# Causal latent attention with a binary-weight MLP: maxima products given in turn with score products, heads in another order

## The chip, the cores and the metric

The kernel runs on the 8 cores of one Trainium2 chip, each with its own share of the work and no exchange between them. The metric is device time in microseconds, that of the slowest core.

## What is computed

The input x has 4 sequences of 1024 tokens with 128 channels. A pre-norm attention layer with 16 heads is followed by a pre-norm MLP whose weights are +1 or -1. Queries, keys and values of 8 channels a head are lifted to 32 latent channels; queries and keys are rotated by position, and the queries are projected once more.

```python
qkv = layernorm(x) @ c_attn_w.T + c_attn_b          # 16 heads of 8 channels
q_lat, k_lat, v_lat = q @ q2l_w.T + q2l_b, k @ kv2l_w.T + kv2l_b, v @ kv2l_w.T + kv2l_b
q_for_k = rotated(q_lat) @ wqk_w.T + wqk_b
att = einsum('bhql,bhkl->bhqk', q_for_k, rotated(k_lat)) * 32 ** -0.5
att = softmax(where(causal, att, -inf))
y = (einsum('bhqk,bhkl->bhql', att, v_lat) @ l2o_w.T + l2o_b) @ cproj_w.T + cproj_b
x = x + y
h = concatenate([layernorm(x), -layernorm(x)])
h = relu(s0 * h @ sign(k0)) * 2; h = relu(s1 * h @ sign(k1)) * 2
x = x + s2 * h @ sign(k2)
```

## The kernel before, in words

Two cores share a sequence: each has every second token as a query (NQ = 512) and all 1024 as keys. The 16 heads form NG = 4 groups of HG = 4. A head has 32 latent channels, so the four heads of a group lie on the 128 partitions one above the other, and a product over one head's channels uses 32 of TensorE's 128 rows: row group 0, 1, 2 or 3, by the head. `rows(tile, h, columns)` takes head h's partitions of a tile.

The softmax is shifted by each query's largest score, found first with 16-bit operands:

- **Maxima steps** `B:g:half:k`. Job k of group g and query half is one head `h` and one or two pieces of up to 512 keys; `JOBS[g][half][k]` holds it, and the heads go round in the order of `HEADS`. A piece is a product of 128 queries with its keys (line 540), followed, where it reaches the diagonal, by a product of 256 columns that adds the mask (line 543). The product goes to one of three banks of PSUM (`JOB_BANKS`, 4 to 6). VectorE reduces each with a maximum (line 895) and counts `max_taken`, which frees the bank. A job waits for what its bank held last (`JOB_BEFORE`, `job_left`), which may also be a step of another kind.
- **Score steps** `S:i:n:hp`. Item i is a group and a query half (`ITEMS`), n a duo of two key tiles, hp the pair of heads (2hp, 2hp+1). For each key tile three products per head (high and low parts of queries and keys, line 573) and one or two that add the shift and the mask (line 579) go to the head's own bank; the two heads take turns, so products come in pairs on two row groups. Then ScalarE takes the exponential of both banks (line 769). There are two pairs of banks: a score step waits for the exponential two steps back.
- **Value steps** `V:i:n` (line 595) multiply a duo's exponentials of four heads by the values, on all 128 rows.
- R, M: the maxima of a group are joined (line 900) and turned (line 554) for the shift. L, W, Q, K, J, U make queries, keys and values; F folds the output weights (F:1 makes `b_y`, lines 613 and 915); E turns results; X is the MLP.

The order of all this is written out by hand in `ORDER`, one list of steps that each engine goes through, doing its part of each in this order. TensorE's part waits at a step for its semaphores and so holds back all steps behind it. The counts `job_filled` and `scored` tell VectorE and ScalarE how far TensorE is.

Of the kernel before, what the change touches and what calls it, by code (L numbers as in the profile page):

```python
# [11 lines left out]
P = 128  # L12
B, T, C = 4, 1024, 128
# [4 lines left out]
HG = P // L  # L18
# [8 lines left out]
SPAN = P * SHARE  # L27
F = 512
FC = F // P
DMA = 16  # L30
# [61 lines left out]
    return [(h, piece) for piece in pieces for h in HEADS]  # L92


HEADS = (2, 0, 3, 1)
JOBS = [[max_jobs(g, half) for half in range(2)] for g in range(NG)]
W_COLS = [[slice(0, HALF), slice(HALF, NQ)]] + [[slice(0, NQ)]] * (NG - 1)
MLP_STEPS = ("turn_y", "project", "turn_xn", "layer0", "layer1", "layer1_end", "layer2")


# [30 lines left out]
STEPS = schedule()  # L131
# [17 lines left out]
for _step, _n in JOB_NO.items():  # L149
    _here = STEPS.index(_step)  # L150
    if _step[0] in "BM" or _here > STEPS.index(("S", 0, 0, 0)):
        _banks = JOB_BANKS if any(s[0] == "B" for s in STEPS[_here:]) else LATE_BANKS
    else:
        _banks = FIRST_BANKS
    _free = [b for b in _banks if LAST_JOB.get(b, "-")[0] != "W" or STEPS.index(("Q", *LAST_JOB[b][1:])) < _here]
    _bank = min(_free, key=lambda b: JOB_NO[LAST_JOB[b]] if b in LAST_JOB else -1)
    JOB_BANK[_step], JOB_BEFORE[_step] = _bank, LAST_JOB.get(_bank)
    LAST_JOB[_bank] = _step

HALVES_DONE = (1, 0)  # L160

# [13 lines left out]
def build(nc, d):  # L175
    with ExitStack() as ctx:
# [129 lines left out]
        def of_half(sems, half):  # L306

            return sems[half if len(sems) > 1 else 0]
# [137 lines left out]
        def _(pe):  # L446
# [11 lines left out]
            def rows(tile, h, columns):  # L458

                return tile[h * L:(h + 1) * L, columns]  # L460

            pe.wait_ge(warm_set, 1)
            warm_up(WARM_UP[0])

            for step in STEPS:
                what = step[0]
                if step in JOB_NO:
                    if JOB_BEFORE[step]:
                        pe.wait_ge(*job_left(JOB_BEFORE[step]))
                    job = bank[JOB_BANK[step]]  # L470
# [53 lines left out]
                elif what == "U":  # L524
# [2 lines left out]
                        last = nc.tensor.matmul(job[:, t * P:(t + 1) * P], xt[n][:, t * P:(t + 1) * P], w_qkv[:, 2 * C:3 * C],  # L527
                                                start=True, stop=True)
                    last.then_inc(job_filled, 1)
                elif what == "B":  # L530
                    g, half, k = step[1:]
                    h, pieces = JOBS[g][half][k]
                    if k == 0:
                        pe.wait_ge(mask_in, DMA)
                        for chunk in range(half + 1):
                            pe.wait_ge(k_hi_kept[g][chunk], 1)
                        pe.wait_ge(of_half(q_hi_kept[g], half), 1)
                    place = 0
                    for i, k0, w in pieces:
                        last = nc.tensor.matmul(job[:, place:place + w], rows(q_hi[g], h, slice(i * P, (i + 1) * P)),  # L540
                                                rows(k_hi[g], h, slice(k0, k0 + w)), start=True, stop=True, skip_group_check=True)
                        if k0 + w == (i + 1) * SPAN:
                            last = nc.tensor.matmul(job[:, place + w - SPAN:place + w], rows(u_b, h, slice(0, P)), rows(w_b, h, slice(0, SPAN)),  # L543
                                                    start=False, stop=True, skip_group_check=True)
                        place += w
                    last.then_inc(job_filled, 1)
                elif what == "M":
                    g, half = step[1:]
                    for n in range(half, 2 if g else half + 1):
# [6 lines left out]
                elif what == "S":  # L556
# [9 lines left out]
                        wait_banks(S_BANKS[hp])  # L566
                    wait(pe, exp_done, m - len(S_BANKS) + 1)
                    heads = (2 * hp, 2 * hp + 1)
                    for j, q0, w, diagonal, place in DUOS[half][n]:
                        keys, queries = slice(j * P, (j + 1) * P), slice(q0, q0 + w)  # L570
                        for keys_of, queries_of in ((k_hi, q_hi), (k_hi, q_lo), (k_lo, q_hi)):
                            for h, b in zip(heads, S_BANKS[hp]):
                                nc.tensor.matmul(bank[b][:, place:place + w], rows(keys_of[g], h, keys), rows(queries_of[g], h, queries),  # L573
                                                 start=keys_of is k_hi and queries_of is q_hi, stop=False, skip_group_check=True)
                        pieces = ((s_mask, 0, OWN), (s_ones, OWN, w)) if diagonal else ((s_ones, 0, w),)
                        for weights, start, end in pieces:
                            if end > start:
                                for h, b in zip(heads, S_BANKS[hp]):
                                    last = nc.tensor.matmul(bank[b][:, place + start:place + end], rows(weights, h, slice(0, P)),  # L579
                                                            rows(shift[:, g, :], h, slice(q0 + start, q0 + end)), start=False, stop=True,  # L580
                                                            skip_group_check=True)
                    last.then_inc(scored, 1)
                elif what == "V":
                    i, n = step[1:]
                    g, half = ITEMS[i]
# [508 lines left out]
```

## Time and profile before

| | before |
|---|---|
| three timed runs | 133.87, 134.59, 146.41 us, median 134.59 |
| span of the profiled execution, slowest core | 132.1 us |
| spans of the eight cores | 128.7 to 132.1 us |
| TensorE, VectorE, ScalarE, GpSimd busy | 93, 63, 55, 45% |

The profiled execution has its span alone, from the first to the last instruction, 132.1 us; no time around it is given. The timed runs include what lies around the span. The run of 146.41 us stands apart from the other two, which are 0.7 us apart.

### The profile page before, as it was taken

What the parts mean: (1) busy time and instruction counts of PE and PEld (TensorE: products, weight loads), DVE (VectorE), ACT (ScalarE), POOL (GpSimd) and SP (SyncE); (2) the same over time, 40 slices, a digit from 0 to 9 for tenths busy, and PEclk for the clock granted to TensorE, in tenths of its full rate; (3) what the DMA queues carried; (4) which work ended last, traced back from release to release, by engine and by line L of the source; (5) the groups of instructions that cost most, each with busy time, mean ns of one, the idle gap of its engine ahead of it and who ended that gap; (6) DMA issues with size and microseconds to landing.
All of it is one profiled execution on the core that took longest, in us unless ns stands there. A gap on an engine that the chain in (4) does not pass through costs nothing.

```text
span 132.1 us, 4034 instructions; the slowest of 8 cores (128.7 to 132.1 us)
## 1 busy us (share of the span) xinstructions
PE 123.3 (93%) x1702; PEld 81.5 (62%) x1702; DVE 82.9 (63%) x182; ACT 72.7 (55%) x121; POOL 60.0 (45%) x64
## 2 busy tenths in 40 slices
PE   6999997999999999999999798999999999789891
PEld 2446654362224678766578476867768787579780
DVE  0562678957799737986488769957743423465521
ACT  0413765146772535993789738635868769422320
POOL 8440499979999998370398930005000002011000
PEclk9999998656885569999999999999999999999999
DMA  4896006988100000000000000000000000000101
GB/s 114 164 303 202 2 0 90 233 243 293 42 0 2 5 0 2 5 0 5 0 5 0 5 0 5 0 5 0 5 0 5 5 5 0 2 5 0 40 0 40
DMA packets 3793, 6.05 MB, mean 46 GB/s; under 512 B 416, under 2 KB 2336, under 8 KB 3776
## 3 DMA queue, kind: packets, MB, share of 16 engines
q1 hardware_dynamic: 3008, 4.72, 12.9%
q10 hardware_dynamic: 768, 1.08, 3.0%
q8 instruction: 13, 0.21, 0.7%
q14 instruction: 4, 0.03, 0.1%
HBM read 4.37 MB, written 0.26 MB: 35 GB/s over the span
## 4 chain that ended last, share of the span: by engine, by line
PE 81%; DVE 10%; ACT 5%; issue 2%; ACTq 0%; DVEq 0%
PE psum L573 13%; PE psum L595 12%; PE psum L540 10%; PE psum L673 5%; PE psum L450 5%; PE psum L506 5%; PE psum L579 4%; PE psum L513 4%; DVE row_max L895 3%; DVE part_max L895 3%; ACT probs L769 3%; PE psum L696 3%; PE psum L502 3%; PE psum L543 3%; PE psum L527 2%
## 5 line engine op out<-in xcount | busy, mean ns | idle before, releaser
L769 ACT ACTIVATE probs<-psum 128x896 f32<-128x896 f32 (+2 forms) x48 | 36.8, 810 | 15.7 <-PE psum L579 12.6
L895 DVE TENSOR_REDUCE row_max<-psum 128x1 bf16<-128x512 f32 (+2 forms) x52 | 30.5, 645 | 6.3 <-PE psum L543 6.3
L540 PE MATMUL psum<-k_hi,q_hi 32*128 32x512 f16 (+1 forms) x96 | 28.1, 374 | 1.6 <-DVE row_max L895 0.6
L895 DVE TENSOR_REDUCE part_max<-psum 128x1 bf16<-128x512 f32 x32 | 20.8, 688 | 7.1 <-PE psum L540 7.0
L573 PE MATMUL psum<-q_hi,k_hi 32*128 32x256 f16 (+1 forms) x192 | 24.3, 250 | 0.6 <-ACT probs L769 0.5
L573 PE MATMUL psum<-q_lo,k_hi 32*128 32x256 f16 (+1 forms) x192 | 24.1, 247 | 0.0
L573 PE MATMUL psum<-q_hi,k_lo 32*128 32x256 f16 (+1 forms) x192 | 23.9, 247 | 0.0
L579 PE MATMUL psum<-shift,pack_masks 32*128 32x64 bf16 (+3 forms) x288 | 23.7, 219 | 0.0
L595 PE MATMUL psum<-probs,vg 128*32 128x256 f32 (+3 forms) x384 | 18.1, 329 | 0.0
L540 PEld LDWEIGHTS psum<-k_hi,q_hi 32*128 32x128 f16 x96 | 8.0, 93 | 13.6 <-DVE row_max L895 6.9
L579 PEld LDWEIGHTS psum<-shift,pack_masks 32*128 32x128 bf16 x288 | 14.7, 96 | 0.7
L595 PEld LDWEIGHTS psum<-probs,vg 128*32 128x32 f32 x384 | 10.9, 109 | 6.2 <-issue 1.3
L543 PE MATMUL psum<-pack_masks 32*128 32x256 bf16 x64 | 14.6, 283 | 0.0
L390 POOL TENSOR_SCALAR rstd<-mv 128x4 f32<-128x4 f32 (+1 forms) x4 | 0.9, 233 | 28.5 <-DVE mv L810 25.4
L573 PEld LDWEIGHTS psum<-q_hi,k_hi 32*128 32x128 f16 x192 | 9.9, 93 | 4.2 <-ACT probs L769 2.4
L573 PEld LDWEIGHTS psum<-q_hi,k_lo 32*128 32x128 f16 x192 | 10.4, 95 | 0.3
L414 POOL TENSOR_TENSOR rope1k<-rope1k,cos_sin 128x512 f32<-128x512 f32 x6 | 7.6, 1268 | 6.2 <-ACT rope1k L733 6.1
L573 PEld LDWEIGHTS psum<-q_lo,k_hi 32*128 32x128 f16 x192 | 10.2, 95 | 0.2
L450 PE MATMUL psum<-warm 128*128 128x512 bf16 x24 | 7.6, 460 | 1.2 <-DVE warm L813 1.2
L414 POOL TENSOR_TENSOR rope0k<-rope0k,cos_sin 128x512 f32<-128x512 f32 x6 | 7.7, 1294 | 1.1 <-ACT rope0k L733 1.1
L506 PE MATMUL psum<-in_parts,lat_w 128*128 128x512 f16 x18 | 7.8, 512 | 0.0
L440 POOL TENSOR_TENSOR x_own<-x_own,b_out 128x128 f32<-128x128 f32 x4 | 1.7, 457 | 13.1 <-DVE b_out L928 13.1
(125 smaller groups left out, 214.0 us busy)
## 6 DMA issues: line engine op xcount, KB each, us to landing
in_parts<-qk_parts SPq DMA_DIRECT2D x6, 192.0 KB, 4.2
cos_sin<-in_cos_sin SPq DMA_DIRECT2D x2, 512.0 KB, 10.0
pack_out<-in_out_w SPq DMA_DIRECT2D x1, 642.5 KB, 6.9
row_max<-in_row_max SPq DMA_DIRECT2D x4, 128.0 KB, 4.3
pack_proj<-in_proj ACTq DMA_DIRECT2D x1, 449.5 KB, 10.1
pack_bits<-in_bits SPq DMA_DIRECT2D x1, 448.0 KB, 7.5
x_keys<-in_x_keys ACTq DMA_DIRECT2D x2, 128.0 KB, 4.6
x_keys<-in_x_keys SPq DMA_DIRECT2D x2, 128.0 KB, 3.7
```

The costliest lines, as they stand in the source:

```text
L414: nc.gpsimd.tensor_tensor(shaped(part, tile), shaped(part, tile), table(part, kind), ALU.mult).then_inc(term[(g, part)][kind], 1)
L450: nc.tensor.matmul(bank[WARM_BANK], warm[:, 0:P], warm[:, :], start=True, stop=True)
L506: last = nc.tensor.matmul(job[:, :], lat_w[:, w, :], in_parts[g][:, cols], start=True, stop=True)
L513: nc.tensor.matmul(job[:, 0:cols.stop - cols.start], wqk[:, :], rope[g % 2]["q"][0][:, cols], start=True, stop=True).then_inc(job_filled, 1)
L540: last = nc.tensor.matmul(job[:, place:place + w], rows(q_hi[g], h, slice(i * P, (i + 1) * P)), rows(k_hi[g], h, slice(k0, k0 + w)), start ...
L543: last = nc.tensor.matmul(job[:, place + w - SPAN:place + w], rows(u_b, h, slice(0, P)), rows(w_b, h, slice(0, SPAN)), start=False, stop=T ...
L573: nc.tensor.matmul(bank[b][:, place:place + w], rows(keys_of[g], h, keys), rows(queries_of[g], h, queries), start=keys_of is k_hi and quer ...
L579: last = nc.tensor.matmul(bank[b][:, place + start:place + end], rows(weights, h, slice(0, P)), rows(shift[:, g, :], h, slice(q0 + start, ...
L595: last = nc.tensor.matmul(bank[Y_BANK][h * L:(h + 1) * L, q0 - half * HALF:HALF], vg[:, j, g * HG + h, :], probs[DUO_NO[step] % RING][:, h ...
L673: last = nc.tensor.matmul(bank[L1_BANKS[m][group]][:, at:at + HALF], w1[:, e, f * P:(f + 1) * P], part[:, e, :], start=e == 0 and s == 0, ...
L769: nc.scalar.activation(probs[duo % RING][:, 2 * hp:2 * hp + 2, 0:w], psum[:, S_BANKS[hp][0]:S_BANKS[hp][1] + 1, 0:w], ACT.Exp, scale=SCALE ...
L895: nc.vector.tensor_reduce(to, source, AX.X, ALU.max).then_inc(max_taken, 1)
```

## The change

`HEADS` becomes (2, 3, 0, 1), so jobs 4m and 4m+1 are heads 2 and 3, and jobs 4m+2 and 4m+3 heads 0 and 1. The order of steps is kept. A maxima step that is the first or second step right behind a score step, and whose head is on the row groups which the score step doesn't use, becomes a rider of that score step: its products are given to TensorE in turn with the score products, as a count of columns says that its row group is free. By the list these are 11 steps of 84. The waits of a rider are given with its first product. The signal `scored` is given by the last score product, ahead of what is left of the riders.

```diff
-HEADS = (2, 0, 3, 1)
+HEADS = (2, 3, 0, 1)
+RIDERS = 2
+START_COLS = 5
+def beside(step):
+    at = STEPS.index(step) + 1
+    riders = []
+    for other in STEPS[at:at + RIDERS]:
+        if other[0] != "B" or JOBS[other[1]][other[2]][other[3]][0] // 2 == step[3]:
+            break
+        riders.append(other)
+    return riders
+BESIDE = {step: beside(step) for step in EXP_NO}
+RIDING = {rider for riders in BESIDE.values() for rider in riders}
...
+            def maxima(step):
+                g, half, k = step[1:]
+                h, pieces = JOBS[g][half][k]
+                if JOB_BEFORE[step]:
+                    pe.wait_ge(*job_left(JOB_BEFORE[step]))
...
+                for i, k0, w in pieces:
+                    masked, end = k0 + w == (i + 1) * SPAN, (i, k0, w) == pieces[-1]
+                    last = nc.tensor.matmul(job[:, place:place + w], rows(q_hi[g], h, slice(i * P, (i + 1) * P)),
+                                            rows(k_hi[g], h, slice(k0, k0 + w)), start=True, stop=True, skip_group_check=True)
+                    if end and not masked:
+                        last.then_inc(job_filled, 1)
+                    yield w
+                    if masked:
...
+                        yield SPAN
+                    place += w
...
+                if what == "B":
+                    if step not in RIDING:
+                        for _ in maxima(step):
+                            pass
+                    continue
...
+                    riders = [(JOBS[r[1]][r[2]][r[3]][0], maxima(r)) for r in BESIDE[step]]
+                    row_free = [0] * HG
+                    run = 0
+                    def ride(now):
+                        for h, products in list(riders):
+                            if now + START_COLS < row_free[h] or next(p for at, p in riders if at == h) is not products:
+                                continue
+                            width = next(products, None)
+                            if width is None:
+                                riders.remove((h, products))
+                            else:
+                                row_free[h] = max(row_free[h], now) + width + START_COLS
...
                             for h, b in zip(heads, S_BANKS[hp]):
                                 nc.tensor.matmul(bank[b][:, place:place + w], rows(keys_of[g], h, keys), rows(queries_of[g], h, queries),
                                                  start=keys_of is k_hi and queries_of is q_hi, stop=False, skip_group_check=True)
+                            run += w + START_COLS
+                            ride(run)
...
-                    last.then_inc(scored, 1)
+                                if (j, end) == (DUOS[half][n][1][0], w):
+                                    last.then_inc(scored, 1)
+                                run += end - start + START_COLS
+                                ride(run)
+                    while riders:
+                        ride(max(row_free))
```

TensorE in the program of before, from the last maxima job ahead of S:1:0:1 (B:1:1:10) to B:1:1:11 behind it. L540 and L543 are maxima products and their masks, L573 and L579 score products, x2 one for each head of the pair; `k_hi1` is group 1's, `k_hi0` group 0's.

```order
L540 MATMUL psum<-k_hi1,q_hi1 128x512
L543 MATMUL psum<-pack_masks 128x256
L573 MATMUL psum<-q_hi0,k_hi0 128x256 x2
L573 MATMUL psum<-q_lo0,k_hi0 128x256 x2
L573 MATMUL psum<-q_hi0,k_lo0 128x256 x2
L579 MATMUL psum<-shift,pack_masks 128x256 x2
L573 MATMUL psum<-q_hi0,k_hi0 128x256 x2
L573 MATMUL psum<-q_lo0,k_hi0 128x256 x2
L573 MATMUL psum<-q_hi0,k_lo0 128x256 x2
L579 MATMUL psum<-shift,pack_masks 128x256 x2
L540 MATMUL psum<-k_hi1,q_hi1 128x512
L543 MATMUL psum<-pack_masks 128x256
```

The same place in the changed program, where these lines are L495, L501, L622 and L630.

```order
L495 MATMUL psum<-k_hi1,q_hi1 128x512
L501 MATMUL psum<-pack_masks 128x256
L622 MATMUL psum<-q_hi0,k_hi0 128x256 x2
L495 MATMUL psum<-k_hi1,q_hi1 128x512
L622 MATMUL psum<-q_lo0,k_hi0 128x256 x2
L622 MATMUL psum<-q_hi0,k_lo0 128x256 x2
L501 MATMUL psum<-pack_masks 128x256
L630 MATMUL psum<-shift,pack_masks 128x256 x2
L622 MATMUL psum<-q_hi0,k_hi0 128x256 x2
```

B:1:1:11 moved from behind the eighth pair of S:1:0:1 to behind its first, with its wait for the bank that B:1:1:8 held, and its mask to behind the third pair.

TensorE in the program of before at S:1:3:0, a short score step, with B:2:1:4 ahead of it and B:2:1:5 behind it.

```order
L540 MATMUL psum<-k_hi2,q_hi2 128x512
L573 MATMUL psum<-q_hi0,k_hi0 128x128 x2
L573 MATMUL psum<-q_lo0,k_hi0 128x128 x2
L573 MATMUL psum<-q_hi0,k_lo0 128x128 x2
L579 MATMUL psum<-shift,pack_masks 128x64 x4
L573 MATMUL psum<-q_hi0,k_hi0 128x64 x2
L573 MATMUL psum<-q_lo0,k_hi0 128x64 x2
L573 MATMUL psum<-q_hi0,k_lo0 128x64 x2
L579 MATMUL psum<-shift,pack_masks 128x64 x2
L540 MATMUL psum<-k_hi2,q_hi2 128x512
L573 MATMUL psum<-q_hi0,k_hi0 128x128 x2
```

And in the changed program.

```order
L495 MATMUL psum<-k_hi2,q_hi2 128x512
L622 MATMUL psum<-q_hi0,k_hi0 128x128 x2
L495 MATMUL psum<-k_hi2,q_hi2 128x512
L622 MATMUL psum<-q_lo0,k_hi0 128x128 x2
L622 MATMUL psum<-q_hi0,k_lo0 128x128 x2
L630 MATMUL psum<-shift,pack_masks 128x64 x4
```

B:2:1:5 moved to behind the first pair of S:1:3:0, with its wait for the bank that F:1 held; it was on head 0 and is on head 3.

## Rows read from the trace of the kernel before

**Rows 1.** The page: busy times; clock by stretch (PE, PEld, DVE, ACT, POOL, clock); cores.

```profile
PE 123.3 (93%) x1702; PEld 81.5 (62%) x1702; DVE 82.9 (63%) x182; ACT 72.7 (55%) x121; POOL 60.0 (45%) x64
...
PE 81%; DVE 10%; ACT 5%; issue 2%; ACTq 0%; DVEq 0%
...
40.00:45.00 5.00, 4.89 (x51) 2.91 (x49) 4.27 (x9) 1.74 (x3) 4.80 (x4) 0.50 0.01 2
core 1: 132.1 us, clock 0.924
core 5: 128.7 us, clock 0.952
```

**Rows 2.** In order of time, S:1:0:0 to S:1:1:0: start, duration, engine, line.

```profile
51.58 0.27 PE L573 MATMUL psum<-q_hi,k_hi 32*128 32x256 f16 x2
51.59 0.38 PE L540 MATMUL psum<-k_hi,q_hi 32*128 32x512 f16 x1
...
51.86 0.38 PE L540 MATMUL psum<-k_hi,q_hi 32*128 32x512 f16 x1
51.91 0.27 PE L579 MATMUL psum<-shift,pack_masks 32*128 32x256 bf16 x2
51.93 0.27 PE L573 MATMUL psum<-q_hi,k_hi 32*128 32x256 f16 x1
...
52.27 4.28 DVE L895 TENSOR_REDUCE row_max<-psum 128x1 bf16<-128x512 f32 x7 [0.46 <-PE psum L543]
...
53.02 0.38 PE L540 MATMUL psum<-k_hi,q_hi 32*128 32x512 f16 x1
...
53.66 1.93 ACT L769 ACTIVATE probs<-psum 128x1024 f32<-128x1024 f32 x2
```

**Rows 3.** S:1:1:1, whose two heads start apart, and its exponential.

```profile
54.82 0.28 PE L573 MATMUL psum<-q_hi,k_hi 32*128 32x256 f16 x1
...
55.26 0.29 PE L573 MATMUL psum<-q_hi,k_hi 32*128 32x256 f16 x2
...
56.32 1.02 ACT L769 ACTIVATE probs<-psum 128x1024 f32<-128x1024 f32 x1 [0.21 <-PE psum L579]
```

**Rows 4.** S:1:3:0 and what follows up to M:2:1; in brackets idle time and its end.

```profile
61.48 0.23 PE L573 MATMUL psum<-q_hi,k_hi 32*128 32x128 f16 x2
61.52 0.16 DVE L915 TENSOR_TENSOR b_y<-psum,pack_out 128x1 f32<-128x1 f32 x1 [1.20 <-PE psum L613]
61.83 0.38 PE L540 MATMUL psum<-k_hi,q_hi 32*128 32x512 f16 x1
62.20 1.12 PE L513 MATMUL psum<-rope1q,pack_wqk 128*128 128x512 f32 x2
...
70.02 3.09 DVE L895 TENSOR_REDUCE row_max<-psum 128x1 bf16<-128x512 f32 x5 [0.41 <-PE psum L543]
74.14 0.27 PE L554 MATMUL psum<-pack_masks,row_max 128*128 128x128 bf16 x2 [0.80 <-DVE row_max L900]
```

**Rows 5.** From B:3:1:6 to the value products V:3:0.

```profile
79.82 0.39 PE L540 MATMUL psum<-k_hi,q_hi 32*128 32x512 f16 x1 [0.16 <-DVE part_max L895]
81.81 4.45 DVE L895 TENSOR_REDUCE row_max<-psum 128x1 bf16<-128x512 f32 x7
...
85.17 0.28 PE L540 MATMUL psum<-k_hi,q_hi 32*128 32x256 f16 x1
...
85.70 3.02 PE L595 MATMUL psum<-probs,vg 128*32 128x256 f32 x64
```

**Rows 6.** S:4:0:0, B:1:0:0 and the score steps behind them.

```profile
89.61 0.28 PE L573 MATMUL psum<-q_hi,k_hi 32*128 32x256 f16 x2
90.07 0.39 PE L540 MATMUL psum<-k_hi,q_hi 32*128 32x512 f16 x1
90.76 1.94 ACT L769 ACTIVATE probs<-psum 128x1024 f32<-128x1024 f32 x2 [1.40 <-PE psum L579]
91.84 0.28 PE L573 MATMUL psum<-q_hi,k_hi 32*128 32x256 f16 x2
```

More of the change, by code:

```diff
@@ L460, in rows @@
                 return tile[h * L:(h + 1) * L, columns]
+            def maxima(step):
[3 more added lines that the diff above has]
+                    pe.wait_ge(*job_left(JOB_BEFORE[step]))
+                job = bank[JOB_BANK[step]]
+                if k == 0:
+                    pe.wait_ge(mask_in, DMA)
+                    for chunk in range(half + 1):
+                        pe.wait_ge(k_hi_kept[g][chunk], 1)
+                    pe.wait_ge(of_half(q_hi_kept[g], half), 1)
+                place = 0
+                for i, k0, w in pieces:
[6 more added lines that the diff above has]
+                    if masked:
+                        last = nc.tensor.matmul(job[:, place + w - SPAN:place + w], rows(u_b, h, slice(0, P)), rows(w_b, h, slice(0, SPAN)),
+                                                start=False, stop=True, skip_group_check=True)
+                        if end:
+                            last.then_inc(job_filled, 1)
+                        yield SPAN
+                    place += w
             pe.wait_ge(warm_set, 1)
@@ L529, in _ @@
                     last.then_inc(job_filled, 1)
[L530 to L546, printed above, removed]
                 elif what == "M":
```

## The prediction

> **What bounds the kernel now.** I read the page's busy times and its chain first [rows 1]. TensorE is busy 123.3 of 132.1 us, and the chain that ended last is 81% TensorE. But "busy" counts a stretch as soon as one product is in the array, and score and maxima products use only 32 of the 128 rows each. So the question is what lies beside what. For that I went to TensorE's rows in order of time.
>
> In rows 2 the score products of one step come in pairs (two heads, two row groups), 0.11 us from pair to pair (the fifth at 51.58, the eighth at 51.91), and these are the last four of the eight pairs of S:1:0:0. The step is followed in the program by three maxima products, B:1:1:8 to 10. The first of them (head 2) starts at 51.59, beside the fifth pair and ahead of three pairs that stand before it in the program; the second product of this kind starts at 51.86. Two products beside a score pair are thus already what this kernel gets, without being written that way: **a product on free row groups starts some three pairs early**. Only a wait of TensorE's queue keeps it back: B:1:1:11 starts at 53.02, because its bank is free only when VectorE has reduced B:1:1:8 (seven reductions from 52.27 in 4.28 us, 0.61 us each, the first done at 52.88 [rows 2]).
>
> Then I asked which engine ends the waits. From 52.3 to 57.1 and from 80.6 to 86.9 VectorE runs reductions back to back [rows 2, 5], seven and more in one row; from 61 to 74 TensorE leads (VectorE waits 0.41 us for it at 70.02 [rows 4]); from 90 to 97 exponentials and score products wait for each other in turn [rows 6].
>
> **What the change does, counted.** A maxima product rides only if it is the first or second step right behind a score step and its head is on the other two row groups. By the list of steps these are 11 of 84 products. They are B:1:1:11, B:1:1:15, B:2:1:5, B:3:1:1, B:3:1:15, B:1:0:0, B:1:0:1, B:3:0:0, B:2:0:3, B:3:0:2 and B:3:0:3. The others stand where they stood, on another head in half of the cases. No instruction is added or removed, and banks are dealt out as before. A rider now stands behind the first pair of its score step, and so does its wait for its bank: if VectorE is late, the other seven pairs wait too, and with them the exponential and everything behind it on TensorE.
>
> *What is taken off TensorE.* The riders' columns: two products of 512 without a mask (B:2:1:5, B:3:1:1), two tails of 4x256 with their masks (B:1:1:15, B:3:1:15), and seven of 512 with a mask of 256: 2x512+2x1024+7x768 = 8448 columns. At 0.11 us for 256 [rows 2] that is 3.6 us, the most that riding could save if none of it lay beside other work today. But B:1:0:0, the best case for the change, starts at 90.07, beside the fifth of eight pairs [rows 6]; and the score step two further on, S:4:1:0, starts at 91.84, once the first exponential from 90.76 has ended (0.97 us for each of the two) and not when TensorE is ready, which has given sixteen pairs by 89.61+16x0.11 = 91.4. So this saves nothing there. B:3:0:3, B:2:0:3 and B:3:0:2 stand ahead of value products that need all rows and that start after a score step which itself waited for an exponential: nothing either. I take 0 for these, 0.1 us as the upper end each.
>
> *Where riders wait.* Four of the eleven have a bank that is freed late.
> 1. B:1:1:11 in S:1:0:1. The first pair goes at 51.93, then TensorE stands until 52.9 and the last seven pairs go from 53.02 to 53.02+7x0.11 = 53.8, where before the step's last products were done when B:1:1:11 started, at about 53.05: 0.7 us later. The exponential of this step started only at 53.66, behind a copy on ScalarE [rows 2]; now it starts near 53.95, 0.3 us later. S:1:1:0 starts near 53.8 rather than 53.30, its exponential 0.3 us later. VectorE has reductions in hand until 54.7 and doesn't notice much.
> 2. B:1:1:15 in S:1:1:1. Its bank waits for the reduction of B:1:1:12, the fifth of the row, done at 52.27+5x0.61 = 55.33. First pair near 54.95, the other seven from 55.4, done at 56.15. Before, the second head of this step was itself late (its first product at 55.26, the first head's at 54.82 [rows 3]), as B:1:1:14 sat on its row group; the new order of heads takes that away. The end was 56.13 then; the exponential started at 56.32 and now at about 56.4. So of places 1 and 2 together **0.05 us** is left, and 0 to 0.3 is the range.
> 3. B:2:1:5 in S:1:3:0. Its bank is freed by VectorE's b_y, which starts at 61.52 and takes 0.16: 61.68 [rows 4]. The score step starts at 61.48 and is short (768 columns a head, 0.33 us). Now the first pair goes at 61.48, the rider at about 61.78, and the last 640 columns end at 61.78+0.27 = 62.05 rather than 61.82. The rider is on head 3, whose scores follow, so S:1:3:1 and then W:3:0 are as late: 62.45 rather than 62.20, **0.25 us**. Behind it TensorE leads up to 70: W:3:0 starts with no idle time ahead of it, and VectorE waits for a maxima product at 70.02 and then runs five reductions into the wait of 0.80 us at 74.14 [rows 4]. So this carries through to 74, over the next stretch of TensorE to 79.8, and into VectorE's run there, hence to the end. The lower end is 0, if something in between was about to wait anyway; the upper 0.3.
> 4. B:3:1:15 in S:3:3:1. Its bank waits for B:3:1:12, the fifth of VectorE's seven from 81.81 (0.64 each): 84.99. Before, its product started at 85.17, behind that release. The rider goes at the same time, with the other pairs of its short step (640 columns, 0.27 us) beside its own 1024 columns (0.44 us), so these still end last, at 85.6, and the value products start at 85.70 as before [rows 5]: 0.
>
> *Heads.* The new order puts B:3:1:6 on head 0, just ahead of S:3:1:0 on heads 0 and 1. Before, both started at 79.82 [rows 5]; now head 0's scores start 0.21 us later, and the exponential of 80.97 with them. The reductions from 80.6 to 86.9 aren't touched, and these end the stretch: 0. B:3:1:5 goes to head 3 behind S:3:0:1 and holds the value products back by up to its own 0.22 us; TensorE waited 0.16 us for VectorE right after [rows 5], which takes most of it: 0. B:2:1:13 and B:1:1:14 leave the row groups of the following scores, which wait for exponentials. I take 0 for all, -0.2 to +0.3 as bounds.
>
> **The sum** is 0.05 + 0.25 + 0 + 0 = +0.3 us on a span of 132.1 us, from 0 - 0.2 - 0.3 = -0.5 to 0.3 + 0.3 + 0.3 = +0.9. The three timed runs before have a median of 134.59 us, 2.5 us above the profiled span; I take that difference as unchanged. Forecast: 134.59 + 0.3 = 134.9. The two close runs before, 133.87 and 134.59, are 0.7 us apart, so such a change can't be seen; 2% of this kernel, 2.7 us, is about what a measurement tells from no change.
>
> **A rule that speaks for the change.** In rows 2 a maxima product starts ahead of three pairs of score products that stand before it. The Trainium skill (TensorE: Matmul & The Clock Gate, Part 3, "The mechanism") says that products start and end strictly in program order, and that only weight loads are pulled ahead. By that rule a product behind a score step could start at its last pair at the earliest, and writing it between the pairs would be the only way to get three row groups at work. This case's starts at 51.59 and 90.07 speak against it.
>
> **Rivals.**
> - *The riders were in the way after all* (the starts in the records are not the products' true ones, and products do run in written order). Then up to 3.6 us go, of which the stretches led by VectorE keep the part of B:1:1:11, B:1:1:15 and B:3:1:15 (2816 columns, 1.2 us): -2.4 us, 132.2. Against it are the starts just named and that score steps on the free head start at 51.93, one head alone. Chance 0.05.
> - *Small gains win*: places 3 and 1 cost nothing, 0.1 us for each of the half-0 riders and an earlier start of the reductions behind B:3:0:0 come through: -0.2 to -1.2, say -0.6: 134.0. Chance 0.2.
> - *Slower: the moved wait is paid in full.* The mechanism is one: VectorE's release, met with one pair given instead of eight. Prices are 0.7 (place 1), 0.35 (2, from 54.95 to 55.33 and the 0.1 to the next pair taken off), 0.25 (3) and up to 0.2 (4), together 1.5 us if nothing behind them had slack; the point from which it decides is that the exponential of the stalled step is the next thing its successor waits for. With ScalarE at 55% and a copy ahead of it at place 1 I don't expect it. 136.1. Chance 0.15.
> - *The change doesn't do what it says*: 73 of 84 products don't ride, and the eleven end at the times they had. 134.6, within 0.1. Chance 0.2, beside the forecast's 0.35.
> - *The clock.* From 40 to 45 us the profiled core was granted 0.50 of TensorE's clock, which is 1.2 GHz, and the cores' spans go with their mean clocks, 132.1 us with 0.924 and 128.7 us with 0.952 [rows 1]. That stretch lies before the first rider, but a core that draws another clock there moves some 3 us either way. Chance 0.05.
>
> **Chances and range.** Within 2% hold the forecast, the small gains, the paid waits, and no effect: 0.9. Faster by over 2%: 0.05 (part of the first rival, part of the clock); slower: 0.05. Range: from 133.2 (small gains to -1.2 and the spread of the runs) to 136.2 (waits paid in full).
>
> **What would show it.** Right: B:1:1:11's product stands near 52.95 with seven score pairs behind it; a hole of 0.9 us between the first and second pair of that step; the exponential behind it 0.3 us later; a hole of about 0.2 us near 61.6 between pairs; value products at 85.7 and the exponentials from 90 to 97 at unchanged distances. Wrong would be: the span shorter by over 1 us with score pairs and riders closer together than three to a 0.11 us step; holes of 0.3 us and more that reach the end; or a step elsewhere that now waits for a row group.

## The result, and the profile after

| | before | changed |
|---|---|---|
| timed runs, median | 134.30 us (8 runs) | 135.24 us (8 runs) |
| ratio, 95% interval | | 1.0099 [1.0059, 1.0139] |
| span of the profiled execution, slowest core | 132.1 us | 134.4 us |

The changed kernel is slower by 1.0%, some 1.3 us, with 0.8 and 1.9 us as the ends of the interval. The ratio leaves out one slow run of each kernel, of 146.41 and 137.00 us; it compares means, and the medians are only 0.94 us apart, since two of the runs that it counts took over 136.4 us (the last section comes back to these). The forecast was no change that can be told, with +0.3 us as its sum. The time, 135.24 us, lies in the range of 133.2 to 136.2, nearer to the forecast of 134.9 than to the 136.1 of the rival that had the moved waits paid in full. But the change can be told: the interval lies clear of 1.

The page after, answering to [rows 1], with the slowest core and the one that was granted most of its clock:

```profile
PE 124.3 (93%) x1702; PEld 81.9 (61%) x1702; DVE 83.1 (62%) x182; ACT 72.7 (54%) x121; POOL 59.8 (44%) x64
PE 80%; DVE 12%; ACT 4%; issue 1%; ACTq 0%; DVEq 0%
core 6: 134.4 us, clock 0.937
core 4: 128.6 us, clock 0.973
```

Spans of cores are of little use here: they differ by 5.8 us in one execution, by the clock that each was granted before 50 us and, on core 6, by 1.6 us of a late fall of the clock (last section). But the starts of value products, read on each core, give stretches that repeat: most to 0.01 or 0.02 us from core to core and from run to run, while a core now and then is 0.1 to 0.3 us off, in the first stretch, in that to V:2:1 or in that to V:4:0. Each number is the median over the eight cores, of the differences of two starts in TensorE's rows. `V:0:0` to `V:7:0` is 62.09 us before and 63.28 us after, +1.19 us, most of the 1.3. What the new order of heads does ahead of V:0:0 can't be read so: V:0:0 starts anywhere from 45.3 to 50.2 us in the changed kernel, by the clock granted until then. e1 to e4, e10 and e11 were timed against the kernel before, and a ratio is given where it came out; the others rest on the stretches alone.

| stretch, us | before | changed | heads alone (e1) | riders alone (e2) | e3 | e4 | e12 | e9 |
|---|---|---|---|---|---|---|---|---|
| V:0:0 to V:1:0 | 8.58 | 8.77 | 8.43 | 8.78 | 8.43 | 8.77 | 8.77 | 8.77 |
| to V:1:2 | 4.98 | 5.17 | 5.17 | 4.97 | 5.17 | 5.17 | 5.17 | 5.17 |
| to V:2:0 | 8.80 | 8.81 | 8.81 | 8.87 | 8.81 | 8.81 | 8.81 | 8.81 |
| to V:2:1 | 2.83 | 2.95 | 3.16 | 2.76 | 2.95 | 3.16 | 2.94 | 2.95 |
| to V:2:3 | 3.41 | 3.62 | 3.63 | 3.80 | 3.63 | 3.63 | 3.63 | 3.63 |
| to V:3:0 | 7.21 | 7.44 | 7.66 | 6.91 | 7.66 | 7.44 | 7.66 | 7.44 |
| to V:4:0 | 11.04 | 11.29 | 11.05 | 11.29 | 11.28 | 11.05 | 11.04 | 11.10 |
| to V:4:2 | 3.85 | 3.92 | 3.86 | 3.88 | 3.92 | 3.86 | 3.86 | 3.92 |
| to V:5:0 | 4.24 | 4.14 | 4.24 | 4.14 | 4.14 | 4.24 | 4.24 | 4.14 |

The two last stretches, to V:6:0 and V:7:0, are 4.64 and 2.50 or 2.51 everywhere.

### The profile page after: what moved, and what is told of

Same layout as the page of the kernel before. It is cut to its first block, busy times and chain, and to the rows that moved or that the text cites. A ratio compares the mean times of both kernels' runs of the same rounds, so it can differ in the third digit from the quotient of the medians.

```text
span 134.4 us, 4034 instructions; the slowest of 8 cores (128.6 to 134.4 us)
## 1 busy us (share of the span) xinstructions
PE 124.3 (93%) x1702; PEld 81.9 (61%) x1702; DVE 83.1 (62%) x182; ACT 72.7 (54%) x121; POOL 59.8 (44%) x64
## 4 chain that ended last, share of the span: by engine, by line
PE 80%; DVE 12%; ACT 4%; issue 1%; ACTq 0%; DVEq 0%
PE psum L622 14%; PE psum L651 13%; PE psum L495 9%; PE psum L468 7%; PE psum L729 5%; PE psum L630 5%; DVE row_max L951 4%; DVE part_max L951 4%; PE psum L501 3%; PE psum L752 3%; PE psum L564 3%; PE psum L553 3%; PE psum L557 3%; ACT probs L825 2%; PE psum L659 2%; PE psum L578 1%
## 5 line engine op out<-in xcount | busy, mean ns | idle before, releaser
L495 PE MATMUL psum<-k_hi,q_hi 32*128 32x512 f16 (+1 forms) x96 | 26.0, 369 | 2.3 <-DVE row_max L951 1.5
L622 PE MATMUL psum<-q_hi,k_hi 32*128 32x256 f16 (+1 forms) x192 | 23.3, 252 | 1.2 <-ACT probs L825 1.2
L622 PE MATMUL psum<-q_lo,k_hi 32*128 32x256 f16 (+1 forms) x192 | 23.2, 249 | 0.0
L622 PE MATMUL psum<-q_hi,k_lo 32*128 32x256 f16 (+1 forms) x192 | 23.1, 249 | 0.0
L630 PE MATMUL psum<-shift,pack_masks 32*128 32x64 bf16 (+3 forms) x288 | 23.0, 221 | 0.0
L651 PE MATMUL psum<-probs,vg 128*32 128x256 f32 (+3 forms) x384 | 19.1, 341 | 0.0
L495 PEld LDWEIGHTS psum<-k_hi,q_hi 32*128 32x128 f16 x96 | 7.6, 93 | 13.7 <-DVE row_max L951 7.2
L630 PEld LDWEIGHTS psum<-shift,pack_masks 32*128 32x128 bf16 x288 | 14.4, 97 | 0.8
L501 PE MATMUL psum<-pack_masks 32*128 32x256 bf16 x64 | 13.4, 284 | 0.0
L622 PEld LDWEIGHTS psum<-q_hi,k_hi 32*128 32x128 f16 x192 | 9.7, 93 | 4.5 <-ACT probs L825 2.9
L468 PE MATMUL psum<-warm 128*128 128x512 bf16 x24 | 9.5, 554 | 1.2 <-DVE warm L869 1.2
L622 PEld LDWEIGHTS psum<-q_hi,k_lo 32*128 32x128 f16 x192 | 10.0, 96 | 0.4
L622 PEld LDWEIGHTS psum<-q_lo,k_hi 32*128 32x128 f16 x192 | 9.7, 95 | 0.3
L729 PE MATMUL psum<-h_hi,w 128*128 128x256 f16 x32 | 7.1, 273 | 0.4 <-DVE h_lo L1010 0.4
```

Of the source, the lines that this page charges most:

```text
L468: nc.tensor.matmul(bank[WARM_BANK], warm[:, 0:P], warm[:, :], start=True, stop=True)
L651: last = nc.tensor.matmul(bank[Y_BANK][h * L:(h + 1) * L, q0 - half * HALF:HALF], vg[:, j, g * HG + h, :], probs[DUO_NO[step] % RING][:, h ...
L729: last = nc.tensor.matmul(bank[L1_BANKS[m][group]][:, at:at + HALF], w1[:, e, f * P:(f + 1) * P], part[:, e, :], start=e == 0 and s == 0, ...
```

## The experiments

**e1 and e2: heads alone, riders alone.**

```diff
-RIDERS = 2
+RIDERS = 0
```

> The order of heads alone: heads 2, 3, 0, 1, and no riders (every maxima product stands behind its score step, as before). Theory A, the heads cost most: a maxima product that lay on a free row group now lies on that of the scores before or behind it; the time rises by 0.7 to 1.1 us of the changed kernel's 1.3 (ratio near 1.007), the stretch from V:2:1 to V:3:0 takes 0.4 us more than before (10.62), that from V:1:0 to V:1:2 takes 4.98 as before. Theory B, the riders' moved waits cost it all: ratio 1.000 to 1.002 and all stretches as before.

Measured: ratio 1.0113 [1.0069, 1.0158]. From V:0:0 to V:7:0 it takes 63.16 us, +1.07 over before. So Theory A holds in the main, and misses in two places: V:2:1 to V:3:0 takes 11.29 us (3.63 + 7.66), 0.67 more and not 0.4, and V:1:0 to V:1:2 takes 5.17 and not 4.98, though nothing rides there.

```diff
-HEADS = (2, 3, 0, 1)
+HEADS = (2, 0, 3, 1)
```

> Riders alone: heads 2, 0, 3, 1 as before, products that are first or second behind a score step and on free row groups given in turn with it (by this head order these are 13: among them B:1:1:11, B:1:1:15 and B:3:1:15, whose banks are freed late, and not B:2:1:5). Theory A: 0 to +0.3 us, ratio 1.000 to 1.002, since these products lay beside the scores already. Theory B: +0.6 us or more, ratio 1.005 and above, at S:1:0:1, S:1:1:1 and S:3:3:1.

Measured: ratio 1.0027 [1.0000, 1.0054], V:0:0 to V:7:0 62.55 us, +0.46. This lies between the two theories. Riding isn't free: V:0:0 to V:1:0 is 0.20 us longer, V:3:0 to V:4:0 0.25, and V:2:1 to V:2:3, where B:3:1:5 rides, 0.39, of which the next stretch gives 0.30 back.

So the order of heads, which I had at nothing, is the larger part, and it isn't the moved waits that make it.

**e3 and e4: riders with free banks, riders with late banks.**

```diff
+LATE = {("B", 1, 1, 11), ("B", 1, 1, 15), ("B", 2, 1, 5), ("B", 3, 1, 15)}
-BESIDE = {step: beside(step) for step in EXP_NO}
+BESIDE = {step: [r for r in beside(step) if r not in LATE] for step in EXP_NO}
```

(e4 has `r in LATE`.)

> The changed kernel with heads 2, 3, 0, 1, but B:1:1:11, B:1:1:15, B:2:1:5 and B:3:1:15, whose banks are freed late, don't ride; the other seven do. Theory A: 0.2 us under the changed kernel (the wait inside S:1:3:0 goes, V:1:0 to V:1:2 back to 4.98), the rest as there, ratio 1.007. Theory B: as before the change, ratio 1.000 to 1.002.

Measured: 1.0087 [1.0060, 1.0114]. V:1:0 to V:1:2 stays at 5.17, where 4.98 was expected: the wait inside S:1:3:0 isn't what costs there. V:0:0 to V:1:0 falls to 8.43, under before.

> The changed kernel with only B:1:1:11, B:1:1:15, B:2:1:5 and B:3:1:15 riding. Both theories: as the changed kernel, ratio 1.008 to 1.011, because the seven riders with free banks change nothing; if these seven cost or save something, it shows as the difference from the changed kernel in the stretches from V:3:0 on (11.29 us to V:4:0 there, 11.04 before).

Measured: no ratio came out. Five of the seven timed runs took 137.4 to 138.5 us (median of all 138.15), and core 0 of the profiled one has the late fall of the clock; the other seven cores have the stretches of the table. V:3:0 to V:4:0 is 11.05: the 0.24 us there belong to the riders with free banks. So both halves of the riders cost something, and both save something: B:3:1:15 takes V:2:3 to V:3:0 from 7.66 to 7.44, and the riders with free banks take V:2:0 to V:2:1 from 3.16 to 2.94 and V:4:2 to V:5:0 from 4.24 to 4.14 (e3 against e1).

**e5, e6, e7: which heads.** The order of heads is changed in one block of jobs of the second halves, no riders.

```diff
-    return [(h, piece) for piece in pieces for h in HEADS]
+    return [(h, piece) for n, piece in enumerate(pieces) for h in (HEADS if (half, n) == (1, 1) else OLD_HEADS)]
...
-HEADS = (2, 3, 0, 1)
+HEADS, OLD_HEADS = (2, 3, 0, 1), (2, 0, 3, 1)
...
-RIDERS = 2
+RIDERS = 0
```

(n is 1, 2 and 3 in e5, e6 and e7.)

> The kernel before, no riders, but heads 2, 3, 0, 1 in jobs 4 to 7 of every group's second half. Theory A by place: B:2:1:5 on head 3 holds S:1:3:1 back, V:1:0 to V:1:2 takes 5.17 us (4.98 before) with no rider there; B:3:1:5 on head 3 makes V:2:1 to V:2:3 3.63 (3.41 before), and B:3:1:6 on head 0 leaves V:2:1 to V:3:0 within 0.1 of 10.62. Rival, the jobs around are at fault: these stretches as before.

> The kernel before, no riders, but heads 2, 3, 0, 1 in jobs 8 to 11 of every group's second half. Theory A by place: B:3:1:10 on head 0 no longer runs beside S:3:2:0 and VectorE waits for it, V:2:3 to V:3:0 takes 7.5 to 7.7 us (7.21 before); B:2:1:10 on head 0 holds up S:2:1:0, and by way of ScalarE's copy and GpSimd's subtraction also VectorE's join at M:2:1, V:2:0 to V:2:1 2.95 (2.83 before). Rival: both belong to jobs 12 to 15 and these stretches are as before.

> The kernel before, no riders, but heads 2, 3, 0, 1 in jobs 12 to 15 of every group's second half. Theory A by place: B:1:1:14 leaves the row group of S:1:1:1, V:0:0 to V:1:0 takes 8.45 us (8.58 before), the one place where the new order helps; B:3:1:14 on head 0 holds up S:3:3:0, which VectorE hides: V:2:3 to V:3:0 7.2 to 7.3; V:2:0 to V:2:1 at 3.0 to 3.1, since the heads alone gave 3.16 there. Rival: all of the loss in V:2:3 to V:3:0 is here, 7.66.

| stretch, us | before | e5, jobs 4 to 7 | e6, jobs 8 to 11 | e7, jobs 12 to 15 | e1 |
|---|---|---|---|---|---|
| V:0:0 to V:1:0 | 8.58 | 8.59 | 8.59 | 8.43 | 8.43 |
| V:1:0 to V:1:2 | 4.98 | 5.17 | 4.97 | 4.98 | 5.17 |
| V:2:0 to V:2:1 | 2.83 | 2.83 | 2.99 | 2.83 | 3.16 |
| V:2:1 to V:2:3 | 3.41 | 3.63 | 3.41 | 3.41 | 3.63 |
| V:2:3 to V:3:0 | 7.21 | 7.20 | 7.43 | 7.44 | 7.66 |

Four of the five are settled by place; only V:2:0 to V:2:1 isn't wholly. Several expectations missed. e5 has V:2:1 to V:3:0 at 10.83 us and not within 0.1 of 10.62: the 0.22 of B:3:1:5 come through, with nothing behind to take them up. e7 has V:2:3 to V:3:0 at 7.44, which VectorE was to hide, and V:2:0 to V:2:1 at 2.83, where 3.0 to 3.1 was expected; e6 has 7.43 there, just under its 7.5 to 7.7.

In e5 the 0.19 us between V:1:0 and V:1:2 are those of B:2:1:5, the only product there whose head changed. TensorE's rows of e5:

```profile
60.55 0.23 PE L622 MATMUL psum<-q_hi,k_hi 32*128 32x128 f16 x2
...
60.80 0.38 PE L495 MATMUL psum<-k_hi,q_hi 32*128 32x512 f16 x1
60.80 0.22 PE L622 MATMUL psum<-q_hi,k_hi 32*128 32x128 f16 x1
...
61.02 0.21 PE L622 MATMUL psum<-q_hi,k_hi 32*128 32x128 f16 x1
...
61.46 0.70 PE L564 MATMUL psum<-rope1q,pack_wqk 128*128 128x512 f32 x1
```

S:1:3:0 starts at 60.55. At 60.80 head 2 of S:1:3:1 starts together with B:2:1:5, and head 3 only at 61.02, when that product of 512 has left its row group; the projection W:3:0, which needs all rows, starts at 61.46, 0.91 us after the scores, against 0.72 before [rows 4]. On head 0 the product lay beside all of S:1:3:1.

e6 and e7 share the loss before V:3:0 evenly, 0.22 and 0.23, which add up to e1's 0.45. But they come by different ways. That of e6 is seen at B:3:1:10, here in the rows of VectorE and TensorE in the changed kernel (core 6):

```profile
82.33 0.28 PE L622 MATMUL psum<-q_hi,k_hi 32*128 32x256 f16 x2 [0.39 <-ACT probs L825]
...
83.11 0.38 PE L495 MATMUL psum<-k_hi,q_hi 32*128 32x512 f16 x2
...
83.63 2.49 DVE L951 TENSOR_REDUCE row_max<-psum 128x1 bf16<-128x512 f32 x4 [0.37 <-PE psum L501]
```

Before, seven reductions ran from 81.81 without a hole [rows 5]. Now B:3:1:10 (head 0) and B:3:1:11 (head 1) both wait for S:3:2:0, which holds these row groups from 82.33 to 83.1, and VectorE waits 0.37 us; in e6 the hole is 0.26 us.

In e7 VectorE has no such hole, and its next join of maxima keeps its distance from V:2:3 (8.40 us, 8.39 before). There it goes through TensorE alone. TensorE's rows of e7 (core 2, where V:2:3 starts at 74.60):

```profile
80.70 0.22 PE L622 MATMUL psum<-q_hi,k_hi 32*128 32x128 f16 x1
...
80.91 0.27 PE L501 MATMUL psum<-pack_masks 32*128 32x256 bf16 x1
...
81.02 0.21 PE L622 MATMUL psum<-q_hi,k_hi 32*128 32x128 f16 x1
...
81.50 0.28 PE L495 MATMUL psum<-k_hi,q_hi 32*128 32x256 f16 x1
```

B:3:1:14, now on head 0, ends with its mask at 80.91, and head 0 of S:3:3:0 starts behind it at 81.02, 0.32 us after head 1; before, both started together. B:3:1:15 follows at 81.50, 6.90 us after V:2:3, where it was 6.67 before (85.17 [rows 5] and V:2:3 at 78.50), and the value products are as much later (7.44 for 7.21). It fits this that B:3:1:15 gains just as much by riding with the new heads (7.66 to 7.44, and e6 alone has 7.43): it then no longer stands behind the scores that are late.

Between V:2:0 and V:2:1 e6 gives 2.99. TensorE waits there for VectorE's join of maxima, which takes 0.84 us before and 0.98 after, where the last one of the kernel takes 0.2. It ends with GpSimd's two subtractions beside it (core 6):

```profile
71.75 2.27 POOL L446 TENSOR_TENSOR k_lo<-rope1k,k_hi 128x512 f16<-128x512 f32 x2 [0.58 <-ACT k_hi L808]
73.09 0.98 DVE L956 TENSOR_TENSOR row_max<-row_max,part_max 128x8 bf16<-128x8 bf16 x1
74.22 0.27 PE L588 MATMUL psum<-pack_masks,row_max 128*128 128x128 bf16 x2 [0.94 <-DVE row_max L956]
```

GpSimd ends at 74.02, VectorE at 74.07. Before, GpSimd ran from 71.66 to 73.94 and the join to 73.99. GpSimd starts behind ScalarE's copy, that behind an exponential, and that behind S:2:1:0, which B:2:1:10 now holds up on head 0: counted from V:2:0, in e6 an exponential ahead of it starts at -2.98 us for -3.14 before, and GpSimd's second subtraction ends at 1.82 for 1.68. No run takes GpSimd's work away, but the traces hold joins with and without it. Of the 448 joins in the fourteen traces (four on each core), 126 start while GpSimd is idle, and these take 0.18 to 0.20 us. The others start beside a GpSimd operation and take up to 1.28 us, and of the 261 that take over 0.21 us all but one end 0.05 or 0.06 us behind that operation. So this join waits for GpSimd to end, and what makes GpSimd late makes it late. The rest of e1's 3.16 is in none of the three blocks alone; jobs 0 to 3 (B:3:1:1 on head 3, next to S:2:3:1 on heads 2 and 3) are left, and weren't tried by themselves.

**e12: which of the riders with late banks.**

```diff
+ALLOWED = {("B", 1, 1, 11), ("B", 3, 1, 1)}
+BESIDE = {step: [r for r in beside(step) if r in ALLOWED] for step in EXP_NO}
```

> The changed kernel with only B:1:1:11 and B:3:1:1 riding. The moved waits of B:1:1:11 and B:1:1:15 cost 0.34 us together against the heads alone (8.77 and 8.43 us from V:0:0 to V:1:0). If it is the wait inside S:1:0:1, it stays at 8.7 or more here; if it is that inside S:1:1:1, it is 8.43 to 8.5. B:3:1:1 is free of a late bank and should be what takes V:2:0 to V:2:1 from 3.16 to 2.95: 2.95 here; if not, 3.16.

Measured: 8.77 and 2.94, so both as in the changed kernel. The wait inside S:1:0:1 costs the whole 0.34 us, that inside S:1:1:1 nothing; B:3:1:1 gives 0.22 back. In the changed kernel (core 6) the wait looks as predicted:

```profile
51.52 0.28 PE L622 MATMUL psum<-q_hi,k_hi 32*128 32x256 f16 x2
...
52.57 0.38 PE L495 MATMUL psum<-k_hi,q_hi 32*128 32x512 f16 x1 [0.51 <-DVE row_max L951]
52.57 0.28 PE L622 MATMUL psum<-q_lo,k_hi 32*128 32x256 f16 x2
...
53.55 1.94 ACT L825 ACTIVATE probs<-psum 128x1024 f32<-128x1024 f32 x2 [0.23 <-PE psum L630]
```

One pair at 51.52, then no score product for 1.05 us, then rider and pairs at 52.57. What it does shows on ScalarE. The first fence is e1 (core 0), where V:0:0 starts at 50.87 and V:1:0 at 59.30, the second e12 (core 0), where they start at 46.02 and 54.79. The last row of each is the first pair of S:1:2:1, which stands ahead of V:1:0 in the program and waits for the third of the exponentials shown:

```profile
54.62 1.93 ACT L825 ACTIVATE probs<-psum 128x1024 f32<-128x1024 f32 x2
56.43 0.64 ACT L808 ACTIVATE k_hi<-rope0k 128x512 f16<-128x512 f32 x1
56.95 1.03 ACT L825 ACTIVATE probs<-psum 128x1024 f32<-128x1024 f32 x1
...
58.11 0.28 PE L622 MATMUL psum<-q_hi,k_hi 32*128 32x256 f16 x2
```

```profile
50.11 1.94 ACT L826 ACTIVATE probs<-psum 128x1024 f32<-128x1024 f32 x2 [0.23 <-PE psum L631]
51.93 0.63 ACT L809 ACTIVATE k_hi<-rope0k 128x512 f16<-128x512 f32 x1
52.45 1.03 ACT L826 ACTIVATE probs<-psum 128x1024 f32<-128x1024 f32 x1
...
53.53 0.28 PE L623 MATMUL psum<-q_hi,k_hi 32*128 32x256 f16 x2
```

Counted from V:0:0, the exponentials start at 3.75 and at 4.09, the copy at 5.56 and 5.91, the third exponential at 6.08 and 6.43: ScalarE has no hole there that could take up the 0.34 us. S:1:2:1 starts at 7.24 and 7.51, and the value products behind it 0.34 us later.

**e8 and e9: what a wait costs when the bank is free.** In the changed kernel no bank is late by more than 0.06 us at S:4:0:0, and yet its second pair starts 0.24 us behind the first instead of 0.11. Core 0, changed kernel:

```profile
87.64 0.22 DVE L965 TENSOR_TENSOR y_sb<-psum,recip 128x64 f32<-128x64 f32 x1
87.80 0.28 PE L622 MATMUL psum<-q_hi,k_hi 32*128 32x256 f16 x2
88.03 0.39 PE L495 MATMUL psum<-k_hi,q_hi 32*128 32x512 f16 x2
88.04 0.28 PE L622 MATMUL psum<-q_lo,k_hi 32*128 32x256 f16 x2
```

e8 gives the riders' waits ahead of the score step:

```diff
+                if step not in RIDING:
+                    maxima_waits(step)
...
+                    for rider in BESIDE[step]:
+                        maxima_waits(rider)
                     wait(pe, exp_done, m - len(S_BANKS) + 1)
```

> The changed kernel, but a rider's waits are given ahead of its score step and not in front of its first product. Theory: a wait in the middle of a score step costs about 0.1 us even when the bank has long been free, because the weights behind it can't be loaded early; then V:3:0 to V:4:0 goes from 11.29 back to 11.05 with the riders still there, and V:0:0 to V:1:0 rises to 8.8 or more, as S:1:0:1 then waits whole. Rival, the third product in the array slows the pairs: 11.29 stays.

Measured: V:3:0 to V:4:0 11.44 us, where the theory had 11.05 and the rival 11.29; V:0:0 to V:1:0 8.88 as foreseen; 63.68 in all. With the waits ahead the pairs are 0.11 us apart again, both riders beside them (core 0):

```profile
88.72 0.22 DVE L973 TENSOR_TENSOR y_sb<-psum,recip 128x64 f32<-128x64 f32 x1
...
89.20 0.28 PE L630 MATMUL psum<-q_hi,k_hi 32*128 32x256 f16 x2 [0.31 <-DVE y_sb L973]
89.21 0.39 PE L501 MATMUL psum<-k_hi,q_hi 32*128 32x512 f16 x2
89.31 0.28 PE L630 MATMUL psum<-q_lo,k_hi 32*128 32x256 f16 x2
```

So products on a third and a fourth row group don't slow a pair, and the rival falls. But the step as a whole starts 0.31 us later after V:3:0, and the stretch's 11.05 didn't come back. A part of this is that B:1:0:1's bank is that of E:2, whose y_sb ends at 88.94 here: the wait on it holds up all pairs instead of seven. The rest is in TensorE's queue, as e9 shows.

e9 leaves the waits where they are, but drops those that repeat what TensorE has waited for in the group's second half:

```diff
-                if k == 0:
+                if k == 0 and (half == 1 or g == 0):
                     pe.wait_ge(mask_in, DMA)
```

> The changed kernel without the four waits that the first maxima job of groups 1 to 3's first half repeats (masks, two key halves, queries; TensorE has passed them all before), so that riders B:1:0:0 and B:3:0:0 have one wait each in place of five. Theory W, each wait takes TensorE's queue about 0.05 us (six waits moved ahead of S:4:0:0 put its start back by 0.32 us): V:3:0 to V:4:0 goes from 11.29 us to 11.10 or less, all other stretches as in the changed kernel. Rival, one wait in the middle costs as much as five, since it is the weights' early loading that stops: 11.25 to 11.29.

(They are three, not four, and five waits had been moved ahead in e8, not six: a first half needs one half of the keys.) Measured: 11.05 to 11.14 on the five cores that have the full clock there, median of all eight 11.10, all else as in the changed kernel. Core 3:

```profile
90.82 0.28 PE L622 MATMUL psum<-q_hi,k_hi 32*128 32x256 f16 x2
90.83 0.49 PE L495 MATMUL psum<-k_hi,q_hi 32*128 32x512 f16 x2
90.93 0.28 PE L622 MATMUL psum<-q_lo,k_hi 32*128 32x256 f16 x2
```

The pairs are 0.11 apart. Three waits on semaphores long reached cost 0.13 us in the middle of S:4:0:0, and 0.10 in S:4:1:0 (second pair 0.21 us behind the first on core 0 of the changed kernel), where B:3:0:0 has three more; with the exponentials in turn behind the scores both count.

But there is no price of 0.04 or 0.05 us for each wait. In e9 each of the two riders keeps one wait, and where no bank is late (core 5) the second pair stands at 0.11; in e2 B:1:0:0 rides alone, with four waits, and it stands at 0.24 as in the changed kernel with five. The semaphore instructions in TensorE's queue tell why. Some of a job's waits stand there as instructions of their own: of B:1:0:0's four, two (lines 490 and 491). In the changed kernel, core 0, these lie between the first pair of S:4:0:0 (87.80) and the riders (88.03), at 87.82 and 87.93; on core 3 of e9 there is none. The view gives count, shortest, median and longest time in ns, and first and last start:

```profile
L490 PEldq EVENT_SEMAPHORE  x1: 51/51/51, 87.8 to 87.8; - x1
L491 PEldq EVENT_SEMAPHORE  x1: 51/51/51, 87.9 to 87.9; - x1
```

They start 0.11 us apart, and the riders 0.11 us behind the second: 0.23 us in place of the 0.11 from pair to pair. A rider's wait for its bank has no such instruction here and costs nothing when the bank is free. In e8 three semaphore instructions stand ahead of S:4:0:0, at 88.74, 88.99 and 89.09, where the changed kernel has two. The second is the one that waits for y_sb; it comes 0.25 us behind the first and not 0.11. So y_sb accounts for 0.14 of the 0.31 us (an estimate from these starts), and instructions of the queue for most of the rest. In e1 these same instructions are passed 0.07 and 0.18 us after the first pair of S:4:0:0, while the queue holds that step's other pairs, and nothing is late there.

**e10 and e11: what helps, together.** Heads as before but 2, 3, 0, 1 for B:1:1:12 to 15; repeated waits dropped; riders B:3:1:15 and B:2:0:3, in e11 B:3:1:10 too.

```diff
+    return [(h, piece) for n, piece in enumerate(pieces) for h in (HEADS if (g, half, n) == (1, 1, 3) else OLD_HEADS)]
...
+ALLOWED = {("B", 3, 1, 15), ("B", 2, 0, 3)}
+BESIDE = {step: [r for r in beside(step) if r in ALLOWED] for step in EXP_NO}
...
+                if k == 0 and (half == 1 or g == 0):
```

> What the runs so far say helps: heads as before but 2, 3, 0, 1 in jobs 12 to 15 of group 1's second half; riders B:3:1:15 and B:2:0:3 alone; the four repeated waits dropped. By the measured stretches: V:0:0 to V:1:0 8.43 us (8.58 before), V:2:3 to V:3:0 7.0 to 7.2 (7.21), V:4:2 to V:5:0 4.14 (4.24), the rest as before; 0.3 to 0.5 us less, ratio 0.996 to 0.998, faster than both. Rival, gains of stretches don't add: ratio 1.000.

> As e10_best with B:3:1:10 riding S:3:2:0 as well. Riders alone took V:2:3 to V:3:0 down to 6.91 us, but behind a late V:2:3. If B:3:1:10 has a part in that, the stretch is 0.1 us shorter than in e10_best; if its bank's wait holds S:3:2:0 up and nothing hides it, 0.1 longer.

Measured: 0.9984 [0.9960, 1.0008] and 0.9971 [0.9936, 1.0007], 61.92 and 61.97 us from V:0:0 to V:7:0, where before has 62.09. Both beat the changed kernel; neither can be told from the one before, so "faster than both" isn't shown, and the stretches give 0.17 and 0.12 us where 0.3 to 0.5 was expected. V:0:0 to V:1:0 is 8.43 as foreseen; B:3:1:15 gives 0.04 us with the old heads and not 0.2 (V:2:3 to V:3:0 7.17 in both, so B:3:1:10 neither gives nor costs); V:4:2 to V:5:0 stays at 4.24. The 0.10 us there belong, by place, to B:3:0:3, the rider that both leave out: the stretch is 4.14 in every kernel in which it rides and 4.24 in all others.

## Why the prediction was right and where it was wrong

The time is in the range, and "within 2%" came true; that such a change can't be seen did not. The sum was +0.3 us, with -0.5 and +0.9 as its own ends, and the stretches show +1.19, outside them. That the time is in the range all the same is luck: the range reached to 136.2 for moved waits paid in full, and what filled it was the order of heads. One of the prediction's own signs of being wrong came true, "a step elsewhere that now waits for a row group". By its own steps:

- **Riding saves next to nothing, as products on free row groups start early anyway**: right in the main. Of 3.6 us of riders' columns 0.54 came back, in three places: B:3:1:15 0.22 (7.66 to 7.44), B:3:1:1 0.22 (3.16 to 2.94), B:3:0:3 0.10. Each was taken at 0. The first is a gain against the new heads only; with the old ones it is 0.04 (e10).
- **Place 1 and 2, +0.05 us**: the step "VectorE has reductions in hand until 54.7 and doesn't notice much" considered the wrong engine. The late exponential was rightly put at 0.3 us, but ScalarE has no hole behind it. Place 1 costs 0.34, place 2 nothing; the new heads give 0.15 back through B:1:1:14. Together +0.19, within the 0 to 0.3 given. The rival of the waits paid in full had the mechanism of place 1, but 0.7 as its price, and another 0.35 for place 2.
- **Place 3, +0.25 us**: +0.19 measured, but not by the wait for b_y that the term was reckoned from. With no rider there (e1, e3, e5) the loss is the same; it is head 3, "whose scores follow", which the prediction names only as the way on.
- **Place 4, 0**: against e1 it is the gain of 0.22 above.
- **Heads, 0 with -0.2 to +0.3**: the step that failed. Alone they cost +1.07 us: 0.19 (B:2:1:5), 0.33 (B:2:1:10 and another), 0.22 (B:3:1:5) and 0.45 (B:3:1:10, B:3:1:14), less 0.15 (B:1:1:14). The prediction considered five products, and left out B:3:1:10, B:2:1:10 and B:3:1:14. For what lies before V:3:0 it gave as cover that the reductions from 80.6 to 86.9 "aren't touched, and these end the stretch". They are touched: B:3:1:10's product lay beside S:3:2:0 and was just in time, and on head 0 it isn't, so that VectorE waits 0.26 us (e6). And they don't end the stretch alone: e7 loses 0.23 us through TensorE with no hole in them. For B:3:1:5 TensorE's wait of 0.16 us right after was to take most of its 0.22; it took nothing (e5: 3.63 for 3.41, and the next stretch 7.20 for 7.21).
- **Riders with free banks, 0, 0.1 us as the upper end each**: the waits in the middle of S:4:0:0 and of S:4:1:0 cost 0.24 us, which no row of before showed.

The changed kernel's terms thus are: heads +1.07, the wait inside S:1:0:1 +0.34, repeated waits +0.24, the shift at V:4:2 +0.06, gains of riders -0.54; in all +1.17 against +1.19. The shift at V:4:2 wasn't tried by itself.

## What to carry to other kernels

When products use a part of the array's rows, their order in the program matters less than which rows their neighbours hold: give each small product a row group that neither the step before nor the one behind it uses, and check every product so, not only those that are moved. Where steps alternate it can't avoid both, and the engine that leads decides: B:2:1:5, where TensorE led, did better on a row group of the step before it, and B:3:1:10, where VectorE had to be fed, on one of the step behind it. A wait moved into a step delays all that follows from that step; look for the hole that would absorb it on the engine behind (here ScalarE), not on the one that releases it. Waits that repeat what is known were free behind a step whose products were still queued (e1), and cost where the next product stood right behind them, inside a step (0.13 us for three) or ahead of it (e8).

## What wasn't expected of the hardware

TensorE starts products on free row groups ahead of earlier ones, in every kernel here, as in [rows 2]: behind S:1:0:0 the first maxima product starts ahead of six score products that precede it, on all eight cores of all fourteen traces. Given in turn, four row groups run side by side at 0.11 us a pair (e8's rows). And a wait already reached can have a price in TensorE's queue: the semaphore instructions there start 0.11 us apart.

In the changed kernel core 6 was granted half its clock from 85.5 us on for 3.4 us, after the full one since 48 us. The columns are the span's stretch, busy time of PE, PEld, DVE, ACT and POOL, and the granted clock:

```profile
82.00:84.00 2.00, 1.67 (x44) 1.57 (x45) 1.63 (x3) 1.81 (x3) 0.00 (x0) 1.00 0.00 0
84.00:86.00 2.00, 2.00 (x45) 1.56 (x42) 2.00 (x4) 1.14 (x2) 0.00 (x0) 0.88 0.00 0
86.00:88.00 2.00, 2.00 (x39) 1.05 (x33) 1.77 (x5) 0.00 (x0) 0.00 (x0) 0.50 0.04 8
```

The 0.50 is the lower level, 1.2 GHz. It costs this core 1.6 us (V:2:3 to V:3:0 8.02 for 7.44, to V:4:0 12.29 for 11.29) and makes it the slowest. Before it TensorE counted as busy for 2.00 of the 2.00 us from 84 on and for 1.67 of those from 82, the ones with S:3:2:0. The other cores had the like (core 5 1.60 us from 82 to 84) and kept their clock. Such a fall, from 83 to 90 us, is on one core of e4 and three of e9, and on none of the other eleven kernels. The kernels that have it all let B:3:1:15 ride with the new heads (e8 does too, without it), so the placing may make it likelier. Three of the changed kernel's eight timed runs took 136.4 to 137.0 us where the others have 135.0 to 135.3; one of the three, at 136.49 us, is the profiled one with this fall, and the other two may be its mark too. Then a part of the 1.0%, though none of the stretches' medians, is the clock's. Neither was tried by itself, and it is left open.
